# Linear layers with their norms moved to ScalarE and their sums to GpSimd, and an expert layer's routing rearranged

### Which function is being tuned?

```python
def _L1_ffn_ref(x, router_w, w1, w2):          # 8 experts, 2 picked per token
    logits = tokens @ router_w.T
    topv, topi = jax.lax.top_k(logits, K)
    w = jax.nn.softmax(topv, axis=-1).astype(tokens.dtype)
    gate = jnp.zeros((T, n_experts), tokens.dtype).at[jnp.arange(T)[:, None], topi].add(w)
    for e in range(n_experts):
        h = jax.nn.gelu(tokens @ w1[e].T, approximate=False)
        y = h @ w2[e].T
        out = out + gate[:, e:e + 1] * y

def _L2_ffn_ref(x, CB, SCB, bias):
    out = jnp.einsum('bsk,nk->bsn', x, CB)
    out = out * (SCB * (1.0 / 127.0)) + bias

def _L3_ffn_ref(x, w_freq_real, w_freq_imag, bias):
    w = jax.lax.complex(w_freq_real, w_freq_imag)
    x_freq = jnp.fft.fft(x, axis=-1)
    y_freq = jnp.einsum('bnd,do->bno', x_freq, w)
    y = jnp.real(jnp.fft.ifft(y_freq, axis=-1))
    return y + bias

x = x + _layernorm(_L1_ffn_ref(_layernorm(x, axis=-1), ...), axis=-1)
x = x + _layernorm(_L2_ffn_ref(_layernorm(x, axis=-1), ...), axis=-1)
x = x + _layernorm(_L3_ffn_ref(_layernorm(x, axis=-1), ...), axis=-1)
```

### Which lines change?

In `linear_layer` VectorE keeps the statistics: one step holds those of the output row b and of the input row b+3. ScalarE normalises input and output with `Identity` and per-token scale and offset, GpSimd adds the result to `x`, and the bias enters the product as a matmul with one row of ones. The buffers of turned row, product and scaled output are doubled, those of the normalised row tripled; the loops are unrolled. In `l2f` the scale is folded into the weight once. In `expert_mlp_layer` the logits of the first half go to banks of PSUM that are idle then, two rows at a time are taken, the turned row has two buffers, the running sums are done as scans, and the ring of blocks has six buffers in place of eight.

```diff
-    RING = 8
+    RING = 6
...
+        def logits_in(u):
+            h, g = u // ROWS, u % ROWS
+            if h > 0:
+                return pt[:, 0, 0:TPB * E]
+            return (px[:, :], pg[:, 0, :])[g // 2][:, g % 2 * TPB * E:(g % 2 + 1) * TPB * E]
...
             def turn_input(u):
                 h, g = u // ROWS, u % ROWS
                 pe.wait_ge(xn_ready, u + 1)
-                wait_from(pe, logits_taken, u)
-                if g == 0:
-                    wait_from(pe, counts_taken, h)
+                wait_from(pe, xT_ready, u)
+                if h > 0:
+                    pe.wait_ge(logits_taken, u)
+                    pe.wait_ge(counts_taken, h)
                 transposes(pe, core, xn[:, h, TPB * g:TPB * (g + 1), :], pt, turned)
 
             def logits(u):
                 pe.wait_ge(xT_ready, u + 1)
                 for j in range(TPB):
                     for k in range(KC):
-                        last = pe.matmul(pt[:, 0, j * E:(j + 1) * E], xT[:, k, j * P:(j + 1) * P], wr[:, k, :],
+                        last = pe.matmul(logits_in(u)[:, j * E:(j + 1) * E], xT[:, u % 2, k, j * P:(j + 1) * P], wr[:, k, :],
                                          start=k == 0, stop=k == KC - 1)
                 last.then_inc(logits_ready, 1)
 
             def counts(h):
                 pe.wait_ge(hot_ready, h + 1)
+                pe.wait_ge(xT_ready, ROWS * (h + 1))
                 for i, left in enumerate((before, ones)):
...
                 wait_from(pe, block_copied, m)
+                if m == 0:
+                    pe.wait_ge(logits_taken, ROWS)
...
+            turn_input(0)
             for u in range(ROWS):
-                turn_input(u)
+                if u + 1 < ROWS:
+                    turn_input(u + 1)
                 logits(u)
...
             def copy_input(u):
                 act.wait_ge(turned, u + 1)
-                act.activation(xT[:, :, :], pt[:, :, :], ACT.Copy).then_inc(xT_ready, 1)
+                wait_from(act, logits_ready, u - 1)
+                act.activation(xT[:, u % 2, :, :], pt[:, :, :], ACT.Copy).then_inc(xT_ready, 1)
...
-            def take_logits(u):
-                own = slice(u % ROWS * TPB, (u % ROWS + 1) * TPB)
-                dve.wait_ge(logits_ready, u + 1)
-                dve.tensor_copy(logit[:, own, :], pt[:, 0, 0:TPB * E].rearrange("p (j e) -> p j e", e=E)).then_inc(logits_taken, 1)
-                dve.wait_ge(logits_taken, u + 1)
+            def take_logits(u, n):
+                own = slice(u % ROWS * TPB, (u % ROWS + n) * TPB)
+                dve.wait_ge(logits_ready, u + n)
+                for i in range(n):
+                    at_row = slice((u % ROWS + i) * TPB, (u % ROWS + i + 1) * TPB)
+                    dve.tensor_copy(logit[:, at_row, :], logits_in(u + i).rearrange("p (j e) -> p j e", e=E)).then_inc(logits_taken, 1)
+                dve.wait_ge(logits_taken, u + n)
...
-                chain.mark(dve.tensor_copy(running[:, :, 0], inner[:, :, 0]))
-                for t in range(1, TILES):
-                    chain.wait()
-                    chain.mark(dve.tensor_tensor(running[:, :, t], running[:, :, t - 1], inner[:, :, t], ALU.add))
-                chain.wait()
+                by_tile = lambda t: t[:, :, :].rearrange("p e t -> p (e t)")
+                chain.link(dve.tensor_tensor_scan(by_tile(running), by_tile(keep), by_tile(inner), 0.0, ALU.mult, ALU.add))
...
-                chain.link(dve.tensor_copy(count[:, 1, :], count[:, 0, :]))
-                for e in range(1, E):
-                    chain.link(dve.tensor_tensor(count[:, 1, e:e + 1], count[:, 1, e - 1:e], count[:, 0, e:e + 1], ALU.add))
+                chain.link(dve.tensor_tensor_scan(count[:, 1, :], ones[:, 0:E], count[:, 0, :], 0.0, ALU.mult, ALU.add))
...
-                for g in range(ROWS):
-                    take_logits(ROWS * h + g)
+                group = 2 if h == 0 else 1
+                for g in range(0, ROWS, group):
+                    take_logits(ROWS * h + g, group)
...
+    AHEAD = 3
...
-        xn = sb("xn", [P, TPB, DIM])
-        xT = sb("xT", [P, KC, SEQ])
+        xn = sb("xn", [P, AHEAD, TPB, DIM])
+        xT = sb("xT", [P, 2, KC, SEQ])
         w = sb("w", [P, KC, DIM])
-        bias = sb("bias", [P, DIM])
+        bias, ones = sb("bias", [1, DIM]), sb("ones", [1, P])
         scale = sb("scale", [P, DIM])
-        y = sb("y", [P, TPB, DIM])
+        tmp = sb("tmp", [P, 2, TPB, DIM])
+        stats, mv, rs = sb("stats", [P, 2, 2 * TPB, 6]), sb("mv", [P, 2, 2 * TPB, 2]), sb("rs", [P, 2, 4, 2 * TPB])
...
-        pt = ctx.enter_context(nc.psum_tensor(f"{name}_pt", [P, KC, SEQ], F32))
-        py = ctx.enter_context(nc.psum_tensor(f"{name}_py", [P, TPB, DIM], F32))
-        loaded, w_ready, w_acc = sem("loaded"), sem("w_ready"), sem("w_acc")
-        xn_ready, turned, xT_ready, y_ready, y_read = (sem(n) for n in ("xn_ready", "turned", "xT_ready", "y_ready", "y_read"))
+        pt = ctx.enter_context(nc.psum_tensor(f"{name}_pt", [P, 2, KC, SEQ], F32))
+        py = ctx.enter_context(nc.psum_tensor(f"{name}_py", [P, 2, TPB, DIM], F32))
...
+            sp.dma_start(bias[:, :], row_of(bias_dram)).then_inc(loaded, 16)
             if out_dram is not None:
                 for b in range(BATCH - 1):
-                    sp.wait_ge(y_read, b + 2)
+                    sp.wait_ge(added, b + 1)
                     store_row(sp, core, out_dram, b, stored)
                 sp.wait_ge(stored, 16 * (BATCH - 1))
 
+        @block.gpsimd
+        def _(pool):
+            pool.memset(ones[:, :], 1.0).then_inc(consts, 1)
+            for b in range(BATCH):
+                pool.wait_ge(y_read, b + 1)
+                xb = core.X[:, TPB * b:TPB * (b + 1), :]
+                pool.tensor_tensor(xb, xb, tmp[:, b % 2, :, :], ALU.add).then_inc(added, 1)
+
         @block.tensor
         def _(pe):
-            pe.wait_ge(loaded, loads)
+            def turn(b):
+                pe.wait_ge(xn_ready, b + 1)
+                wait_from(pe, xT_ready, b - 1)
+                if b == 1 and dft:
+                    pe.wait_ge(w_ready, 2)
+                transposes(pe, core, xn[:, b % AHEAD, :, :], pt[:, b % 2, :, :], turned)
+
+            def product(b):
+                pe.wait_ge(xT_ready, b + 1)
+                wait_from(pe, y_read, b - 1)
+                if b == 0:
+                    pe.wait_ge(w_ready, W_STEPS)
+                for j in range(TPB):
+                    for k in range(KC):
+                        pe.matmul(py[:, b % 2, j, :], xT[:, b % 2, k, j * P:(j + 1) * P], w[:, k, :], start=k == 0, stop=False)
+                    last = pe.matmul(py[:, b % 2, j, :], ones[:, :], bias[:, :], start=False, stop=True)
+                last.then_inc(y_ready, 1)
+
+            turn(0)
+            pe.wait_ge(consts, 1)
+            pe.wait_ge(loaded, LOADS)
...
-                pe.wait_ge(w_ready, 3)
-
-            def row(b):
-                pe.wait_ge(xn_ready, b + 1)
-                transposes(pe, core, xn, pt, turned)
-                pe.wait_ge(xT_ready, b + 1)
-                if not (isinstance(b, int) and b == 0):
-                    pe.wait_ge(y_read, b)
-                for j in range(TPB):
-                    for k in range(KC):
-                        last = pe.matmul(py[:, j, :], xT[:, k, j * P:(j + 1) * P], w[:, k, :], start=k == 0, stop=k == KC - 1)
-                last.then_inc(y_ready, 1)
-
-            row(0)
-            with pe.Fori(1, BATCH) as b:
-                row(b)
+            for b in range(BATCH):
+                if b + 1 < BATCH:
+                    turn(b + 1)
+                product(b)
 
         @block.scalar
         def _(act):
+            def identity(out, src, step, at):
+                return act.activation(out, src, ACT.Identity, bias=rs[:, step % 2, 1, at:at + 1], scale=rs[:, step % 2, 0, at:at + 1])
+
+            def normalise(b, step, at):
+                act.wait_ge(stats_done, step + 1)
+                wait_from(act, turned, b - AHEAD + 1)
+                for j in range(TPB):
+                    last = identity(xn[:, b % AHEAD, j, :], core.X[:, TPB * b + j, :], step, at + j)
+                last.then_inc(xn_ready, 1)
+
             def copy_xT(b):
                 act.wait_ge(turned, b + 1)
-                act.activation(xT[:, :, :], pt[:, :, :], ACT.Copy).then_inc(xT_ready, 1)
+                wait_from(act, y_ready, b - 1)
+                act.activation(xT[:, b % 2, :, :], pt[:, b % 2, :, :], ACT.Copy).then_inc(xT_ready, 1)
+
+            def finish(b, step):
+                act.wait_ge(stats_done, step + 1)
+                wait_from(act, added, b - 1)
+                for j in range(TPB):
+                    last = identity(tmp[:, b % 2, j, :], py[:, b % 2, j, :], step, j)
+                last.then_inc(y_read, 1)
+
+            normalise(0, 0, 0)
             copy_xT(0)
-            with act.Fori(1, BATCH) as b:
-                act.wait_ge(y_ready, b)
```

(91 more changed lines are left out.)

### What does the profiler show before the change?

One profiled execution on the slowest core, in us unless ns is written; L12 is line 12 of the kernel. 1 busy time (PEld: TensorE's weight loads), 2 busy tenths in 40 slices (PEclk: granted clock), 3 DMA queues, 4 the chain that ended last, 5 costly groups with the idle time before them and its releaser, 6 DMA issues. The chain is left out here.

```text
span 6376.5 us, 68071 instructions
## 1 busy us (share of the span) xinstructions
PE 4369.1 (69%) x19525; PEld 2303.3 (36%) x19724; DVE 4616.7 (72%) x10426; ACT 2877.2 (45%) x5656; POOL 2875.3 (45%) x2084
## 2 busy tenths in 40 slices
PE   4400100898857998898899884598488887488884
PEld 2200000555533333333333332365234333244443
DVE  6699998554267999999999997412666665555557
ACT  3222222113436666666666652343244443277770
POOL 1289898002336887887888883122311110000000
PEclk7655555898878999999999998699688888699997
DMA  0200000002523444444444444132322220244431
GB/s 32 79 0 0 1 0 0 15 0 62 162 81 116 142 146 137 144 149 146 142 147 150 143 149 145 63 94 78 96 72 64 72 64 17 45 74 71 67 48 34
DMA packets 288202, 517.40 MB, mean 81 GB/s; under 512 B 36815, under 2 KB 197262, under 8 KB 287598
## 3 DMA queue, kind: packets, MB, share of 16 engines
q1 hardware_dynamic: 262510, 467.06, 25.3%
q0 software_dynamic: 12288, 33.57, 1.6%
q10 hardware_dynamic: 13056, 12.59, 0.6%
HBM read 428.82 MB, written 84.28 MB: 80 GB/s over the span
## 5 line engine op out<-in xcount | busy, mean ns | idle before, releaser
L1873 POOL TENSOR_TENSOR scans_G<-scans_G,scans_Cs 128x1024 f32<-128x1024 f32 x512 | 1226.1, 2399 | 357.1 <-DVE scans_G L1949 353.8
L1949 DVE TENSOR_TENSOR_SCAN scans_G<-scans_dA,scans_B 128x1024 f32<-128x1024 f32 x512 | 1169.4, 2284 | 58.9 <-ACT scans_dA L1723 7.0
L1571 PE MATMUL scans_py<-scans_G,ident 128*128 128x512 f32 x2048 | 988.2, 606 | 8.4 <-POOL scans_G L1873 5.6
L1723 ACT ACTIVATE scans_dA<-scans_delta,scans_A 128x511 f32<-128x511 f32 x1024 | 669.1, 717 | 250.3 <-DVE scans_G L1949 248.8
L1941 DVE TENSOR_TENSOR scans_B<-scans_B,scans_du 128x1024 f32<-128x1024 f32 x512 | 617.9, 1207 | 3.0 <-PE scans_B L1559 1.6
L1571 PEld LDWEIGHTS scans_py<-scans_G,ident 128*128 128x128 f32 x2048 | 391.9, 193 | 370.8 <-issue 284.0
L1559 PE MATMUL scans_B<-scans_parts,scans_pick 128*128 128x512 bf16 x940 | 292.2, 386 | 224.2 <-DVE scans_G L1949 218.1
L3283 DVE CUSTOM_DVE_ANT_0 causal_prob<-causal_far,causal_pscore 128x384 f32<-128x384 f32 (+3 forms) x512 | 243.5, 485 | 277.3 <-PE causal_pscore L3046 268.3
L480 PE MATMUL scan_pk<-ident,qkv 64*128 64x64 f32 x384 | 51.9, 317 | 542.9 <-ACT scan_kqv L508 509.9
L525 ACT ACTIVATE scan_seen<-scan_states 128x1024 f32<-128x1024 f32 x128 | 131.1, 1024 | 617.4 <-DVE scan_states L637 470.8
L2808 ACT ACTIVATE lsh_prob<-lsh_pscore,lsh_top 128x512 f32<-128x512 f32 x256 | 175.9, 687 | 459.7 <-DVE lsh_top L2887 458.9
(11 more groups left out here) (470 smaller groups left out, 10323.8 us busy)
## 6 DMA issues: line engine op xcount, KB each, us to landing
scans_Cs<-c_rows SPq DMA_DIRECT2D x512, 512.0 KB, 3.7
lsh_stack<-lsh_query_parts SPq DMA_DIRECT2D x256, 128.0 KB, 3.0
causal_stack<-qk_parts SPq DMA_DIRECT2D x256, 128.0 KB, 6.9
lsh_others<-lsh_angles SPq DMA_DIRECT2D x64, 256.0 KB, 4.2
sorted_x<-scan_blank SPq DMA_DIRECT2D x2, 6144.0 KB
moe_xs<-sorted_x SPq DMA_DIRECT2D x48, 256.0 KB, 3.3
moe_sorted_y<-moe_ys ACTq DMA_DIRECT2D x48, 256.0 KB, 3.7
qk_parts<-causal_parts SPq DMA_DIRECT2D x24, 512.0 KB, 4.2
```

The source lines that it names most:

```text
L1571: done = pe.matmul(py[:, c % 2, :], core.ident[:, :], G[:, s % REUSE, i, :], start=False, stop=q == NQ - 1 and i == Q - 1)
L1723: done = act.activation(dA[:, s % RING, i, 1:], delta[:, p, c, 1:], ACT.Exp, scale=A[:, side(b), c, Q * q + i:Q * q + i + 1])
L1873: pool.tensor_tensor(G[:, s % REUSE, :, :], G[:, s % REUSE, :, :], Cs[:, s % RING, :, :], ALU.mult).then_inc(hc_ready, 1)
L1949: dve.tensor_tensor_scan(flat(G[:, s % REUSE, :, :]), flat(dA[:, s % RING, :, :]), flat(B[:, s % 2, :, :]), 0.0, ALU.mult, ALU.add).then_i ...
```

### How fast was the old version?

| | |
|---|---|
| time, median of 3 runs | 6376.76 us (6374.53 to 6377.94) |
| profiled execution, its own time | 6378.35 us |
| its span | 6376.5 us |
| busy: TensorE / VectorE / ScalarE / GpSimd | 4369.1 / 4616.7 / 2877.2 / 2875.3 us |
| granted TensorE clock, mean | 0.837 |
| `l2f`: first and last scaling of a product (L3454, 8 in all) start at | 5387.0 and 5492.3 us |
| `l3f`: last sum into `x` (L175) starts at | 6370.85 us |
| GpSimd add of 128 x 1024 f32 (L1873), mean | 2399 ns |

### Did it help?

New time over old: 0.9919, so faster.

The changed kernel took 6324.41 us (median of four, 6320.28 to 6329.78) against 6375.65 us before: a ratio of 0.9919, 95% interval 0.9907 to 0.9931, or 51 us less. The forecast was 97 us less, 6280 us, and its range ended at 6312 us.

The account below looks back on a forecast made before the run. The prediction took VectorE to bound the kernel in the two linear layers. Savings of 42 us (last linear layer), 46 (first) and 9 (expert layer) summed to 97 us, giving 6280 us, range 6256 to 6312.

Parts of the forecast that it names:

- a product with its bias counted as 6.5 us: Linear layers, TensorE: sixteen matmuls at 5.5 us plus four bias matmuls make about 6.5 us, less if the clock rises.
- The bias matmuls: Linear layers, TensorE: four bias matmuls a row bring the product from 5.5 us to about 6.5.
- VectorE as the bound, with a loop of 8.5 us a row: Linear layers: a two-row loop of statistics, two normalisations and a product, 6.5 + 2.0 + 2.0 + 6.5 = 17.0 us, 8.5 a row.
- VectorE's step of eight tiles: Linear layers: one statistics step per row over eight tiles, estimated at 6.5 us, between one step of 4.3 and two.
- ScalarE's sets of four: Linear layers: ScalarE takes two sets of four normalisations, 2.0 us each.
- The periods saved: Linear layers: seven periods save 7 x (14.5 - 8.5) = 42 us in the last, 7 x (15.0 - 8.5) = 46 in the first.
- The start of a layer: Linear layers: three rows' statistics ahead of the weights on VectorE, counted as even with the first norm taken off it.
- The slower side: Linear layers: GpSimd's adds double VectorE's statistics (13 us), product at half speed (13 us); 15 us a row, 6385 us; slower 0.02.
- The expert layer: Expert layer: overlapping second-layer logits saves perhaps 5 us, scans for running sums and count some 4 us; 9 in the sum.

### Why was the prediction wrong in size?

The main cause: in the linear layers TensorE's granted clock fell to 1.2 GHz when TensorE idled between two rows of the batch, and the bias matmuls, which use one row of the array, kept it there through work without a pause: for 44.5 us in the first linear layer, for 14 and again for 38 us in the last. A row then cost 14.2 us of TensorE alone where 8.5 us in all had been forecast. With the idle pieces filled by useless transposes the kernel took 6285 us, 88 us less than before; with as many bias matmuls spread over 128 rows it took 6286 us, 90 us less; the change as made gave 51 us. Either link of the chain taken away returns nearly all that was missing from the forecast of 97 us. The transposes show what the clock alone is worth. The 128 rows also shorten a product with its bias at the full clock, from 6.7 to 5.2 us, so their gain is not the clock's alone.

- **The step that failed: a product with its bias counted as 6.5 us, "less if the clock rises".** The forecast took 5.5 us for the 16 matmuls of a row's product from the last linear layer before, where the granted clock was 0.62 to 0.79, added 1.0 us for four bias matmuls, and let this sum move only down. Measured: 6.7 us at 2.4 GHz and 12.6 us at 1.2 GHz (four tiles of 3.15 us). Seven of the fourteen periods from row to row were 12.6 us or longer. The seven periods gave 29.0 us in the first linear layer and 13.8 us in the last, where 46 and 42 had been forecast.
- **The bias matmuls were miscounted.** The code calls four for a row, but each float32 call stands as two matmuls in the trace, as the product's eight calls stand as 16. So there are eight, and they took 3.9 us a row in the last layer and not 1.0. That 6.5 us lies near the 6.7 measured at the full clock is luck: too few matmuls, priced at a lower clock.
- **VectorE as the bound, with a loop of 8.5 us a row: right for before, and after only at the full clock.** VectorE's step of eight tiles took 6.1 us against the 6.5 forecast, ScalarE's sets of four 2.1 and 1.9 us against 2.0. With the transposes, at the full clock throughout, seven rows took 61.0 us in either layer, 8.7 a row. At 1.2 GHz TensorE's 14.2 us a row is longer than the loop.
- **The periods saved.** Seven periods of 14.5 us were counted for the last layer before, but its first and last output stood 95.8 us apart and not 101.7, since the last row prepares no next one: 6 us too many were counted.
- **The start of a layer, counted as even.** From the first statistics to the first output the first linear layer took 14.8 us before and 22.2 after; from the first load to the first output the last one took 36.6 and 32.3. Together that is 3 us lost.
- **The slower side: it had GpSimd's adds double VectorE's statistics and the product run at half speed, giving 6385 us.** Its loop of 15 us a row gives about 6371 us by the forecast's own terms (7 x 0.5 us more in the last layer, none in the first, 9 us less in the expert layer). The statistics kept their length: four took 1.41 us before and 1.43 after. But the adds did hold VectorE's small operations of 0.17 us: in the linear layers of four traces (the change as made, with the transposes, without the bias, with 128 rows) 28 of them lasted 0.28 to 2.35 us, and each ended within 0.04 us of the end of an add. In the kernel as made this came to 3.7 us over both layers. The product at half speed came true in seven of fourteen periods.
- **The expert layer: 9 us forecast.** From its first normalisation to the first scatter it became 9.0 us shorter (79.2 to 70.2), as forecast, and by its end 14.8 us in the traces; with the linear layers put back the changed expert layer alone made the kernel 9 us faster, with an interval of 3 to 15.

On the clock the Trainium skill, in "TensorE: Matmul & The Clock Gate" (What's actually happening), says that the throttled state is the default and that activity releases it. The kernel with 128 rows agrees: 0.50 for 2.7 us of work, then 0.98. The changed kernel does not agree so plainly: the clock came back only after 14 and 44.5 us of work without a pause, and not at all in the last 38 us. The same page warns (Seeing it yourself) that the gate has been seen stuck for over 50 us, at a quarter of the clock; here it was a half. The measurement decides.

Why one row in the bias matmuls has this effect is not settled by these runs; shown is that it goes away when the rows are changed. At the full clock, too, a tile with its bias took 1.69 us with one row and 1.30 with 128, so the one-row matmuls may hold TensorE up in a way that the profile counts as busy; that is not shown. Nor is it known why the bucket attention, which was not touched, was 13.8 us shorter in the changed kernel's profile. It goes with the linear layers: 857.0 to 862.3 us in the five traces with the changed ones, 870.9 and 874.1 us in the two with those of before.

### What carries over to other kernels?

When VectorE's work is taken off, TensorE comes to the front, and its share must then be priced at both clocks, with the granted clock of the stretch beside it. TensorE can fall to the lower clock when it pauses for its neighbours between the products of two rows, so look at the pauses, not only at busy time. A matmul with one row of ones looks like a cheap way to add a bias by its count of columns, but here it was the dearest part of the change: spread over 128 rows, where it adds the same bias, it made the kernel 90 us faster than before in place of 51. Matmuls are counted in the trace and not in the code: here four calls were eight.

### What was not expected of the hardware?

- TensorE's granted clock stayed at 1.2 GHz for 38 us while TensorE was busy without a pause (14.20 of 14.20 us in a row), with 8 of the 24 matmuls of a product and its bias on one row of the array; with all 24 on 128 rows it was back after 2.7 to 5.2 us in the last layer.
- Even at 2.4 GHz a tile of four matmuls and its bias took 1.69 us with the bias on one row and 1.30 us with it on 128 rows, for the same columns.
- Twenty transposes without use before three rows of each of two layers (2.40 us a time) made the kernel 36 us faster; the clock then stayed at 1.00 in every stretch.
- A VectorE operation of 0.17 us lasted up to 2.35 us when it fell into a GpSimd add of 2.3 us, and it ended with the add; four statistics in a row kept their 1.4 us.
